# Two gated layers on one core: a third buffer for turned x, loads spread further apart, down products one tile later, and half of the turned context rows loaded during attention

### What does this kernel compute?

```python
x = x + tanh(g_xattn[0]) * conv_attention(ctx, ctx, layernorm(x), taps, D)   # 32 heads of 8
x = x + tanh(g_ffn[0]) * ffn0(layernorm(x))      # hidden 1408, ternary weights, 8-bit rows
x = x + tanh(g_xattn[1]) * attention(layernorm(x), ctx, mask)
x = x + tanh(g_ffn[1]) * ffn1(layernorm(x))      # hidden 2048, sign weights, 8-bit groups of 64
# conv_attention: kv = k_i * v_j per head; y = causal_conv(kv, taps) + kv * D; out_j = sum_i y_ij * q_i
# ffn: w3q( quant( silu(w1q(quant(x))) * w2q(quant(x)) ) )
```

### Which lines change?

There are five parts. The first tile's convolution (`first_conv`) reads its Toeplitz tile from the taps directly instead of from a padded copy to which D has been added, adds D on VectorE, and starts with blocks that need no turned `x`; GpSimd forms the first pairs ahead of the first norms. `q_ext` has three buffers, and `copy_q` waits for the products that read the third-last tile. Around the change of stage after the convolution, some VectorE operations are reordered. Of the turned context rows four are loaded in stage A and four in stage C; 8 chunks of the second FFN's weights come by the start of attention, 8 in it, and the last 8 in stage B. In stage B the down product of tile n-2 follows the up products of tile n, and two are left for the end.

```diff
-        q_ext = [view(R_M + k * 768, [G, 384]) for k in range(2)]
+        q_ext = [view(off, [G, 384]) for off in (R_M, R_M + 768, R_F + 5120)]
...
-                    rows = kpad[n * G:n * G + G, :]
+                    if n == 2:
+                        sp.wait_ge(s_kpad, 16)
+                    rows = (kpad if n >= 2 else taps_in)[n * G:n * G + G, :]
...
                 load_context(0)
+                load_toeplitz(0)
                 load_x(0)
                 load_x(1)
                 load_context(1)
+                load_toeplitz(1)
                 load_x(2)
-                sp.wait_ge(s_kpad, 16)
-                load_toeplitz(0)
                 load_x(3)
-                load_toeplitz(1)
...
                 for t in range(NT + 1):
                     if t < NT - 2:
                         turn_x(t + 2)
-                    if t < B:
-                        load_rows(t)
...
+                    if t % 4 == 0 and t < NT:
+                        load_rows(t // 4)
-                    if 2 <= t < NT - 1:
-                        load_b(t - 2)
+                    if t % 2 == 1 and 3 <= t < NT - 1:
+                        load_b((t - 3) // 2)
...
                 load_memory(0)
                 load_memory(1)
+                load_b(6)
+                load_b(7)
                 store_between(NT - 2)
                 store_between(NT - 1)
                 for b in range(2, B):
+                    if b + 2 < B:
+                        load_rows(b + 2)
                     load_memory(b)
                     reload(B + b - 2)
-                    if b >= 3:
-                        load_b(NT - 6 + b)
+                    if b >= 4:
+                        load_b(b + 4)
                 reload(NT - 2)
-                load_b(NT + 2)
+                load_b(12)
                 reload(NT - 1)
-                for j in range(NT + 3, NBC):
+                for j in range(13, 2 * PERW):
                     load_b(j)
...
                 fb_turn_x(0)
+                load_b(2 * PERW)
                 fb_turn_x(1)
+                for j in range(2 * PERW + 1, NBC):
+                    load_b(j)
...
-                ln_root(pool, 0, 0)
-                conv_offset(0)
                 pairs(0)
-                for n in (1, 2):
+                for n in range(3):
                     ln_root(pool, 0, n)
                     conv_offset(n)
...
+                def first_conv():
+                    pe.wait_ge(s_kv, 1)
+                    pe.wait_ge(s_sq, 1)
+                    pe.wait_ge(s_tfix, 2)
+                    conv_block(0, 0, 3)
+                    conv_block(0, 0, 2)
+                    turn_q(0)
+                    conv_block(0, 0, 1)
+                    pe.wait_ge(s_qc, 1)
+                    conv_block(0, 0, 0).then_inc(s_y, 1)
+                    turn_q(1)
...
                 c_turn_x(0)
-                a_down_product(NT - 2)
                 c_turn_x(1)
                 for i in range(NT):
                     scores(i)
+                    if i == 0:
+                        a_down_product(NT - 2)
...
-                pe.wait_ge(s_bs, NBC)
+                pe.wait_ge(s_bs, 2 * PERW)
                 b_chunk(0, 0)
...
                     for c in range(2 if n == 0 else 0, NCB):
                         b_chunk(n, c)
-                    if n >= 1:
-                        b_down(n - 1)
+                    if n == 2:
+                        pe.wait_ge(s_bs, NBC)
+                    if n >= 2:
+                        b_down(n - 2)
...
+                b_down(NT - 2)
                 b_down(NT - 1)
...
                 def copy_q(n):
                     act.wait_ge(s_xt, n + 1)
-                    if n >= 2:
-                        act.wait_ge(s_prod, 2 * n - 2)
+                    if n >= 3:
+                        act.wait_ge(s_fold, 2 * n - 4)
...
-                    if t >= 3:
-                        sign_b(t - 3)
+                    if t % 2 == 1 and t >= 5:
+                        sign_b((t - 5) // 2)
...
-                    if i >= 3 and NT - 6 + i < NBC:
-                        sign_b(NT - 6 + i)
+                    if 3 <= i < 13:
+                        sign_b(i + 3)
...
                     for c in range(NCB):
                         fb_silu(n, c)
+                        if n < 2:
+                            sign_b(2 * PERW + NCB * n + c)
...
+                def fold_first_d(n):
+                    dve.wait_ge(s_tp[n], 16)
+                    for hh in range(G):
+                        diag = toep[n][:, hh, 0:P]
+                        nc.vector.scalar_tensor_tensor(diag, at(ident[:, :], P - 1, [[-1, P]]),
+                                                       d_first[:, n * G + hh:n * G + hh + 1], diag, ALU.mult, ALU.add
+                                                       ).then_inc(s_tfix, 1)
...
                     fb_product(n, 0)
-                    if n >= 2:
-                        b_residual(n - 2)
+                    if n >= 3:
+                        b_residual(n - 3)
...
-                b_residual(NT - 2)
-                b_residual(NT - 1)
+                for n in range(NT - 3, NT):
+                    b_residual(n)
```

More of the change, by code:

```diff
@@ L85, in flamingo_two_layers @@
         d_sb = sb("d_sb", [H, 1])
+        d_first = sb("d_first", [P, 2 * G])
         valid = sb("valid", [P, B])
@@ L88, in flamingo_two_layers @@
         asm = sb("attention_scalars", [P, 4, 4])
-        fb_sm = sb("b_scalars", [P, 2, 8])
+        fb_sm = sb("b_scalars", [P, 4, 8])
         R_A = 0
@@ L179, in flamingo_two_layers @@
         s_dadd = sem("d_folded")
+        s_dfirst = sem("d_first_loaded")
+        s_tfix = sem("toeplitz_d_added")
         s_kpad = sem("taps_stored")
@@ L267, in flamingo_two_layers @@
         h_T = [[sem(f"h_transposed{i}_{half}") for half in range(2)] for i in range(2)]
+        g_ds = sem("g_down_scaled")
         g_dn = sem("g_down_done")
@@ L584, in _ @@
                         b_norm(1)
+                b_norm(2)
+                b_norm(3)
                 for n in range(NT):
-                    if n + 2 < NT:
-                        b_norm(n + 2)
+                    if n + 4 < NT:
+                        b_norm(n + 4)
                     pool.wait_ge(g_r, n + 1)
@@ L596, in turn_q @@
                     pe.wait_ge(s_xh, n + 1)
-                    if n >= 1:
+                    if n >= 2:
                         pe.wait_ge(s_qc, n)
-                    if n >= 2:
                         pe.wait_ge(s_prod, 2 * n - 3)
                     for lb in range(LB):
-                        last = nc.tensor.transpose(bank4(0)[:, lb, :], xh_c[n % 2][:, lb * P:lb * P + P], ident[:, :])
+                        last = nc.tensor.transpose(bank4(4 if n == 1 else 0)[:, lb, :], xh_c[n % 2][:, lb * P:lb * P + P], ident[:, :])
                     last.then_inc(s_xt, 1)
@@ L617, in conv_block @@
                     return last
+                def first_conv():
[9 more added lines that the diff above has]
+                    turn_q(1)
+                    conv_block(0, 1, 3)
+                    conv_block(0, 1, 2)
+                    conv_block(0, 1, 1)
+                    pe.wait_ge(s_qc, 2)
+                    conv_block(0, 1, 0).then_inc(s_y, 1)
                 def conv(n):
@@ L623, in conv @@
                     pe.wait_ge(s_sq, n + 1)
-                    pe.wait_ge(s_tp[n % 2], 16 * (n // 2 + 1))
-                    if n >= 1:
-                        pe.wait_ge(s_prod, 2 * n - 1)
+                    if n == 1:
+                        pe.wait_ge(s_tfix, 4)
+                    else:
+                        pe.wait_ge(s_tp[n % 2], 16 * (n // 2 + 1))
+                    pe.wait_ge(s_prod, 2 * n - 1)
                     for lo in CONV_ORDER:
@@ L631, in conv @@
                     last.then_inc(s_y, 1)
-                    if n >= 1:
-                        pe.wait_ge(s_prod, 2 * n)
+                    pe.wait_ge(s_prod, 2 * n)
                     if n >= 2:
@@ L743, in b_down @@
                     else:
-                        pe.wait_ge(t_fac, 1)
+                        pe.wait_ge(t_fac, 2)
                     for half in range(2):
@@ L753, in _ @@
                 pe.wait_ge(s_const, 5)
-                turn_q(0)
-                for n in range(NT):
+                first_conv()
+                for n in range(1, NT):
                     conv(n)
@@ L782, in _ @@
                         readout(i - 2)
-                    if i == NT - 1:
+                    if i == NT - 2:
                         pe.wait_ge(t_red, 1)
-                        nc.tensor.matmul(bank(7)[:, 0:3], ones[:, :], tot[:, 4:7], start=True, stop=True).then_inc(t_tot, 1)
+                        pe.wait_ge(f_r, NT)
+                        nc.tensor.matmul(bank(7)[:, 0:2], ones[:, :], tot[:, 4:6], start=True, stop=True).then_inc(t_tot, 1)
                 pe.wait_ge(g_xT[0], 16)
-                pe.wait_ge(s_bs, NBC)
```

(113 more changed lines are left out.)

9 lines of the change are left out of this document (3 added, 6 removed).

### What did one profiled run look like?

One profiled execution on the slowest core, in us unless ns is written; L12 is line 12 of the kernel. 1 busy time (PEld: TensorE's weight loads), 2 busy tenths in 40 slices (PEclk: granted clock), 3 DMA queues, 4 the chain that ended last, 5 costly groups with the idle time before them and its releaser, 6 DMA issues.

```text
span 779.0 us, 9462 instructions
## 1 busy us (share of the span) xinstructions
PE 709.3 (91%) x3160; PEld 391.5 (50%) x3160; DVE 619.5 (80%) x1216; ACT 373.4 (48%) x541; POOL 245.3 (31%) x299
## 2 busy tenths in 40 slices
PE   3999999987989999977988989999999999999975
PEld 2767767765634444445654434444444444444431
DVE  1888988787989999754877698888888888888860
ACT  3154865354167778744764153334444444444430
POOL 5477687786545444232421001000000000000000
PEclk9999999999999999998999999999999999999996
DMA  7473273131049999979521034544443444333323
GB/s 258 143 269 123 61 268 117 70 93 35 7 121 220 227 204 150 218 203 318 178 82 28 1 68 81 82 82 81 82 77 73 81 82 69 74 74 65 68 60 81
DMA packets 140080, 90.97 MB, mean 117 GB/s; under 512 B 118848, under 2 KB 118848, under 8 KB 140032
## 3 DMA queue, kind: packets, MB, share of 16 engines
q1 hardware_dynamic: 138320, 86.01, 46.2%
q0 software_dynamic: 1280, 4.20, 1.8%
q10 hardware_dynamic: 432, 0.17, 0.2%
HBM read 53.04 MB, written 8.47 MB: 79 GB/s over the span
## 4 chain that ended last, share of the span: by engine, by line
PE 58%; DVE 26%; issue 5%; ACT 4%; DMA 4%; POOL 2%; SPq 1%; ACTq 0%; POOLq 0%; DVEq 0%
PE psum L732 27%; PE psum L749 14%; PE psum L614 10%; DVE phase_space L1020 3%; PE psum L693 3%; DVE phase_space L1068 3%; DVE phase_space L1029 2%; DVE a_scalars L1074 2%; DVE psum L1022 2%; DVE ln_bn L273 2%; PE psum L715 2%; DMA phase_space<-in_L_weights 2%; DVE a_scalars L1050 1%; DMA phase_space<-phase_space 1%; DVE phase_space L1035 1%
## 5 line engine op out<-in xcount | busy, mean ns | idle before, releaser
L732 PE MATMUL psum<-phase_space 128*128 128x512 f16 x1024 | 224.1, 379 | 2.8 <-DVE phase_space L1167 2.8
L614 PE MATMUL psum<-phase_space 128*128 128x288 f32 x640 | 168.7, 417 | 15.3 <-ACT phase_space L812 15.3
L732 PEld LDWEIGHTS psum<-phase_space 128*128 128x128 f16 x1024 | 100.1, 98 | 124.6 <-DVE phase_space L1167 3.8
L614 PEld LDWEIGHTS psum<-phase_space 128*128 128x128 f32 x640 | 121.1, 195 | 52.0 <-ACT phase_space L812 21.7
L749 PE MATMUL psum<-phase_space 128*128 128x512 f16 x512 | 116.0, 386 | 9.4 <-DMA phase_space<-phase_space 9.4
L589 POOL DMA_DIRECT2D out<-x_sb x16 | 9.5, 593 | 334.7 <-DVE x_sb L1200 334.7
L749 PEld LDWEIGHTS psum<-phase_space 128*128 128x128 f16 x512 | 50.7, 99 | 72.2 <-issue 13.7
L659 PE MATMUL psum<-phase_space 128*128 128x512 bf16 (+1 forms) x384 | 81.0, 366 | 5.4 <-DVE phase_space L1068 4.4
L982 ACT ACTIVATE phase_space<-psum,b_scalars 128x512 f32<-128x512 f32 x64 | 43.5, 682 | 85.3 <-PE psum L732 79.7
L988 ACT ACTIVATE phase_space<-phase_space,magic 128x1024 f32<-128x1024 f32 x32 | 36.5, 1148 | 88.9 <-DVE phase_space L1181 88.9
L284 POOL TENSOR_TENSOR ln_rs<-ln_ve,neg_half 128x1 f32<-128x1 f32 x64 | 35.8, 560 | 131.3 <-DVE ln_nm L279 130.9
(11 more groups left out here) (106 smaller groups left out, 1030.6 us busy)
## 6 DMA issues: line engine op xcount, KB each, us to landing
phase_space<-in_L_weights SPq DMA_DIRECT2D x24, 512.0 KB, 5.6
phase_space<-in_L_weights SPq DMA_DIRECT2D x12, 704.0 KB, 6.9
phase_space<-kpad SPq DMA_DIRECT2D x16, 512.0 KB, 4.2
phase_space<-in_context_heads SPq DMA_DIRECT2D x16, 384.0 KB, 4.8
x_sb<-in_x_tiles SPq DMA_DIRECT2D x16, 256.0 KB, 4.5
phase_space<-in_context_turned SPq DMA_DIRECT2D x8, 512.0 KB, 4.6
x_between<-x_sb SPq DMA_DIRECT2D x16, 256.0 KB
x_sb<-x_between SPq DMA_DIRECT2D x16, 256.0 KB, 6.2
```

Source lines behind the costliest of these rows:

```text
L614: last = nc.tensor.matmul(at(bank(4 * hh + lo), 0, [[64, B], [1, NP]]), toep[n % 2][:, hh, (lo - li) * P:(lo - li + 1) * P], kv[n % 2][:, ...
L732: last = nc.tensor.matmul(bank(2 * (m % 3) + w), fb_qT[n % 2][:, kk % 2, kk // 2, :], b_wT[w][:, kk // 2, c * 512:(c + 1) * 512], start=(k ...
```

### How fast was the old version?

| what | value |
|---|---|
| median of three runs | 780.79 us |
| the profiled execution: its time, its span | 780.78 us, 779.0 us |
| TensorE (PE) busy | 709.3 us, 91% |
| VectorE (DVE) busy | 619.5 us, 80% |
| ScalarE (ACT) busy | 373.4 us, 48% |
| mean granted TensorE clock | 0.976 |
| down products of the second FFN (L749), 16 tiles | 116.0 us busy, 9.4 us idle before them |

### What was expected?

The prediction took TensorE, busy 91% of the span, to bound the kernel. Gains of 4.5, 7, 4, 2 and 7 us less a 3 us loss summed to 21.5 us, giving 759 us, range 751 to 769.

### Did it help?

Change in run time: -3.9%.

The changed kernel takes 749.64 us (748.78 to 750.83 in four runs) against 780.32 us: a ratio of 0.9613, 95% interval 0.9585 to 0.9642, or 30.7 us less. The profiled execution spans 749.0 us against 779.0.

The account below looks back on a forecast made before the run.

Parts of the forecast that it names:

- The start: Before the first convolution matmul: start near 10 us instead of 14.61, with first pairs formed ahead of the norms; 4.5 us gained.
- The convolution: Convolution's last blocks: the third buffer removes ordinary waits for the copy of turned x, not long ones; 7 us gained.
- Stage A and attention: Stage A: fewer loads between down products' transposes, 4 us gained; attention: two weight chunks loaded ahead, 2 us gained.
- The fear that 2 MB of context rows would crowd attention: Attention: 2 MB of context rows added to a DMA already 0.83 busy, set against loading ahead; 2 us still gained.
- Stage B: Second FFN: one more down product fills the end's wait, 7 us gained; three tiles without down products at entry, 3 lost.
- The rival outcome: Attention and stage B's first tiles: ScalarE waits for loads ahead of softmax and SiLU, costing 27 us; near 786 us; slower 0.03.

### Why the forecast had the right side and too small a size

The main cause of the gain is the third buffer for the turned x. Put alone into the kernel before, it takes the time to 764.44 us, a ratio of 0.9798 (0.976 to 0.9836), about half of the 30.7 us; taken out of the changed kernel, it costs 13.7 us. It does not make the copy faster. It lets ScalarE copy as soon as TensorE has turned the tile, where before it sat idle for 4.95 us in a step until VectorE was done with the old buffer, and TensorE behind it.

**The start, forecast 4.5 us, measured 4.1.** The first convolution matmul went from 14.6 to 10.5 us. The size was right; no run takes the parts of this step (pairs ahead of the norms, Toeplitz tile read directly, turns behind the first blocks) apart.

**The convolution, forecast 7 us, measured 16.1.** This is the term that failed. The forecast saw 15.3 us of waits for the copy of the turned x, kept the long ones as ScalarE's own work, and gave the buffer only the ordinary ones. It was wrong twice:
- The wait in the profile is less than the wait costs. An ordinary half showed 0.63 us of idle time; its twenty matmuls took 5.91 us from first start to end with the break (131.65 to 137.56) and 5.02 us without, so the break cost 0.89 us. Tiles 1 to 11 went from 128.0 to 118.4 us. (The last four gained 7.1 us, and the first lost 0.6.)
- The long waits were not ScalarE's work with the weights. That holds only for one of 1.5 us, which stays after the change. The other two stood in the last four tiles; before the change, on TensorE and then on ScalarE:

```profile
171.73 2.70 PE L614 MATMUL psum<-phase_space 128*128 128x288 f32 x6 [1.87 <-ACT phase_space L812]
188.57 2.48 PE L614 MATMUL psum<-phase_space 128*128 128x288 f32 x6 [4.31 <-ACT phase_space L812]
```

```profile
170.81 0.60 ACT L810 ACTIVATE phase_space<-psum 128x512 f32<-128x512 f32 x1 [3.00 <-DVE phase_space L1029]
186.95 0.81 ACT L854 ACTIVATE phase_space<-phase_space,magic,a_scalars 128x512 f32<-128x512 f32 x1 [5.03 <-DVE a_scalars L1056]
187.67 0.57 ACT L810 ACTIVATE phase_space<-psum 128x512 f32<-128x512 f32 x1
```

The wait of 1.87 us was of the ordinary kind: the copy (L810) stood until VectorE had finished with the old buffer. Ahead of the wait of 4.31 us the copy stood behind ScalarE's rounding of the first FFN's input (L854), which had itself waited 5.03 us for a scale from VectorE. The buffer put alone into the kernel before ended the first, and left the second at 3.9 us: the last four tiles went from 52.4 to 47.1 us. The second ended with VectorE's scales moved ahead of its second products: the changed kernel takes 45.3 us, and with the old order put back it takes 47.1 us again, with a wait of 3.9 us. The forecast left the reordered VectorE work out of its sum altogether, though the diff had it: with the old order put back the whole kernel took 753.79 us, 4.2 more by the medians.

**Stage A and attention, forecast 6 us, measured 11.9.** The direction was right, and the credit too small. The forecast gave 4 us to shorter waits of stage A's down products, through fewer loads between their transposes, and 2 us to the attention. Up to the last tile's scales stage A went from 125.6 to 121.2 us, and the stretch from there to stage B from 90.0 to 82.5. The spread of the weight chunks is the larger part: with the old loads put back the two took 123.5 and 89.6 us. Its worth was not in the down products: they wait 2.6 us with the old loads put back and 2.0 us without, against 8.0 before. It was mostly in the scores, which with the old loads put back wait 14.9 us for a copy behind ScalarE's sign of a late chunk, against 9.4. The other part is the VectorE order, 2.2 us at the entry of stage A. Much of the fall from 8.0 us is no gain: the longest of these waits, 4.1 us, stood ahead of a down product that the change puts behind the first scores, and now the first scores wait 3.4 us. The fear that 2 MB of context rows would crowd attention was needless, and so was moving them: with all rows back in stage A the ratio was 0.9612 against 0.9613.

**Stage B, forecast 4 us gained, measured 2.1 lost.** The forecast set 7 us at the end against 3 us at the entry. The end gained more: from the last up product to the end the time fell from 31.9 to 28.6 us with one more down product, 6.9 us, in it, so 10.2 us. Beside 7.5 us of waits, the clock's loss went: before, after 9.4 us idle, the last 32 matmuls took 9.95 us where the 32 ahead of the gap took 7.07. But the entry cost 10.2 + 2.1 = 12.3 us, not 3. The timeline of TensorE after the change shows most of it:

```profile
421.61 5.31 PE L761 MATMUL psum<-phase_space 128*128 128x512 f16 x16 [2.46 <-DVE phase_space L1211]
434.72 16.59 PE L761 MATMUL psum<-phase_space 128*128 128x512 f16 x64 [7.79 <-DMA phase_space<-phase_space]
```

One wait of 7.8 us is new, and the matmuls on either side of it are slow: 16 took 5.31 us instead of 3.63, and 64 took 16.59 instead of 13.98, 4.3 us together, at a granted clock of 0.68 and 0.84. The forecast compared VectorE's rate with that of the up products; its own 3.7 us a tile over three tiles would have been 11 us, and it does not say how that became 3. Nor did the loss come as a lag on every tile; the limit was one late tile, the turned x of the third. Its scaling stands on VectorE behind the whole hidden tile of the first, and with no down product in front the TensorE reaches it 6.9 us sooner. With the later down products alone in the kernel before, no weights being loaded in these tiles, the entry cost 7.0 us: the end saved 8.5 (31.9 + 6.9 - 30.3), and stage B as a whole 1.5. The whole kernel took 779.05 us, a ratio of 0.9992 (0.9967 to 1.0016). The other 5.4 us are the last eight weight chunks signed by ScalarE in these tiles: without them stage B took 352.9 us instead of 358.3.

So the later down products were no gain here; they moved the idle time from the end to the beginning of the stage. The rival outcome, slower at 786 us because ScalarE waits for loads ahead of each softmax and SiLU, with a price of 27 us that no row gives, did not come: the scores' waits behind ScalarE went from 10.7 us to 9.4.

### What carries over to other kernels?

When an engine in the middle of a chain waits only for its output buffer, count what another buffer frees on everything behind it in that engine's order, not only the idle time that the last engine shows; an interrupted run of matmuls loses more than the gap. Moving work later in a stage to fill its tail opens the same gap at its head unless the first tiles' inputs also come earlier: price the head by the latency of the first late tile and the slow matmuls behind the wait, not only by the rate of the engine that makes it. And put every reordering that a diff has into the sum, also those that look like tidying.

### What did the runs show of the hardware?

A short break in a stream of matmuls cost 0.89 us, of which the profile shows 0.63 as idle.

TensorE's granted clock fell behind a long gap. In the stretch of the last 32 matmuls of the kernel before, behind 9.4 us of idle time, it was 0.71, a mean between the levels of 1.2 and 2.4 GHz, against 1.00 ahead of the gap:

```profile
731.00:747.30 16.30, 16.30 (x77) 7.37 (x76) 10.70 (x18) 6.52 (x9) 0.59 (x1) 1.00 0.43 82
763.80:774.00 10.20, 9.95 (x32) 3.73 (x32) 0.21 (x1) 0.00 (x0) 0.00 (x0) 0.71 0.30 48
```

The Trainium skill, page "TensorE: Matmul & The Clock Gate", part 1 on the clock gate, says that the throttled state is the default and that activity releases it; this trace agrees, with 9.95 us for what took 7.07.

The fold of the products on VectorE (L1035) takes 0.69 us in half of its 32 calls and up to 3.24 us. One long case, in the timeline of the kernel before:

```profile
157.93 2.75 POOL L470 TENSOR_TENSOR phase_space<-phase_space 128x1536 f32<-128x1536 f32 x1
158.03 3.19 DVE L1035 TENSOR_TENSOR phase_space<-phase_space 128x512 f32<-128x512 f32 x1
```

It begins 0.10 us after GpSimd's pair product and ends 0.54 us after it. The Trainium skill, page "SBUF — State Buffer", section "Who interferes with whom", says that a VectorE instruction with two inputs in SBUF contends with a GpSimd instruction that reads SBUF. The trace agrees: 3.19 us against 0.69. No run here moved the one away from the other.
